# Operand loads with outermost dimension 16 and 64, and Y stored once per third of the channels

## What was changed

The operand loads gt and yt read the same bytes with the two outer loops of the source exchanged, so the outermost dimension becomes 16 and 64 where it was 8 and 2, and the partitions hold the rows in another order; the weights of the projection are laid out to match. Y is stored once per third, in rows of 16 x 33 elements, where it was stored in two halves with rows of 8 x 33; one semaphore counts the stores in place of two, and the store of every third is issued in the second part of the first block of the next quarter of a body.

```diff
-            def y_store(n, k, half):
-                sp.wait_ge(ylo, filt_no(n, k + 1, 4 * half + 4))
+            def y_store(n, k):
+                sp.wait_ge(ylo, filt_no(n, k + 1, 8))
                 sp.sem_inc(issued, 1)
                 for h in range(2):
-                    sp.dma_start(dram(a["Y1"], (n % RING) * Y1N + k * C * Y1W + 1 + (16 * h + 8 * half + 1) * TP,
-                                      [[Y1W, C], [HID * Y1W, 32], [1, HALF // 2]]),
-                                 view(y[:], half * (HALF // 2), [[HALF, 32], [1, HALF // 2]], C, C * h)).then_inc(y_out[half], 16)
+                    sp.dma_start(dram(a["Y1"], (n % RING) * Y1N + k * C * Y1W + 1 + (16 * h + 1) * TP,
+                                      [[Y1W, C], [HID * Y1W, 32], [1, HALF]]),
+                                 view(y[:], 0, [[HALF, 32], [1, HALF]], C, C * h)).then_inc(y_out, 16)
...
             def tiles(n, G):
                 until(sp, cv, (n * NG + G - 2) * UNITS)
-                for half in range(2):
-                    sp.wait_ge(y_out[half], (n * KC + G // 8 + 1) * 32)
+                sp.wait_ge(y_out, (n * KC + G // 8 + 1) * 32)
...
                 sp.dma_start(gt[k][:], dram(a["Gd"], (n % RING) * GDN + k * P * 32 * GW + at * 32 * GW,
-                                            [[512 * GW, 8], [2 * GW, 16], [1, 2 * GW]])).then_inc(d_in[k], 16)
+                                            [[2 * GW, 16], [512 * GW, 8], [1, 2 * GW]])).then_inc(d_in[k], 16)
                 sp.dma_start(yt[k][:], dram(a["Y1"], (n % RING) * Y1N + at * 2 * HID * Y1W + k * C * Y1W + 1 + TP,
-                                            [[HID * Y1W, 2], [Y1W, C], [1, 32 * TP]])).then_inc(d_in[k], 16)
+                                            [[Y1W, C], [HID * Y1W, 2], [1, 32 * TP]])).then_inc(d_in[k], 16)
...
-                        if h == 0 and sub == 1:
-                            if w == 0 and tr == 0:
-                                y_store(n, 1, 1)
-                            elif tr == 1 and F and has_front:
-                                y_store(fn, F - 1, 0)
-                            elif tr == 0 and w != 2 and (w == 1 or after):
-                                y_store(*((n, 2) if w == 1 else (n + 1, 0)), 1)
+                        if h == tr == 0 and sub == 1:
+                            if w < 2:
+                                y_store(n, w + 1)
+                            elif w == 3 and after:
+                                y_store(n + 1, 0)
...
             def unfold_high(n, F, s):
                 act.wait_ge(freed, slot_no(n, F, s) + 1)
-                until(act, y_out[s // 4], (n * KC + F - 1) * 32)
+                until(act, y_out, (n * KC + F - 1) * 32)
...
-    d["w1c"] = w1.reshape(KC, C)[:, p % C].T
+    d["w1c"] = w1.reshape(KC, C)[:, p // 2].T
...
-    d["w3"] = np.concatenate([wx, wx])
-    d["wg"] = wg.transpose(2, 0, 3, 1, 4).reshape(P, KC, C)
+    d["w3"] = np.repeat(wx, 2, 0)
+    d["wg"] = wg.transpose(0, 3, 2, 1, 4).reshape(P, KC, C)
```

More of the change, by code:

```diff
@@ L630, in stage2 @@
         ylo = sem("y_lo")
-        y_out = [sem(f"y_stored{b}") for b in range(2)]
+        y_out = sem("y_stored")
         c_in = [sem(f"tiles_in{b}") for b in range(3)]
@@ L816, in _ @@
                 x_load(0, qq)
-            for k in range(2):
-                for half in range(2 - k):
-                    y_store(0, k, half)
+            y_store(0, 0)
             for G in range(2):
```

## The computation

```python
def _L1_conv_ref(x, w_in, fft_w, w1, w3, w5, w_out):
    x = _conv(x, w_in, 0, 1)                    # 64 -> 192 channels
    xp = ...                                    # patches of 16 x 16
    xf = jnp.fft.rfft2(xp.astype(jnp.float32)) * fft_w
    xp = jnp.fft.irfft2(xf, s=(P, P))
    x = ...                                     # back to rows: this is Y below
    x1 = _conv(x, w1, 0, c)
    x3 = _conv(x, w3, 1, c)                     # depthwise 3 x 3
    x5 = _conv(x, w5, 2, c)                     # depthwise 5 x 5
    g = jax.nn.gelu(x1, approximate=False)
    out = _conv(jnp.concatenate([g * x3, g * x5, x1], axis=1), w_out, 0, 1)
    return out

x = x + _L0_conv_ref(_gn(x), L0_conv_gates)
x = x + _L1_conv_ref(_gn(x), L1_conv_w_in, ...)
```

## Where the time went without the edit

| | before |
|---|---|
| median of 3 runs | 13595.78 us (13591.34 to 13631.33) |
| profiled execution | 13601.37 us, span 13599.3 us |
| TensorE matmul / weight load | 8996.4 us (66%) / 4847.9 us (36%) |
| VectorE, ScalarE, GpSimd | 5359.2 us (39%), 3763.5 us (28%), 3599.5 us (26%) |
| DMA | 1491694 packets, 1915.94 MB, mean 141 GB/s, hardware queue 55.6% of 16 engines' span |
| mean granted TensorE clock | 0.818 of full speed |

### Profiler output for the unedited kernel

How to read it: one execution, slowest core, us unless ns; L and a number is a source line. 1 busy time by engine, 2 the same in 40 slices (tenths; PEclk the granted TensorE clock), 3 DMA queues, 4 the chain that set the end, 5 groups by cost and what they waited for, 6 DMA issues and landing times.

```text
span 13599.3 us, 191789 instructions
## 1 busy us (share of the span) xinstructions
PE 8996.4 (66%) x68304; PEld 4847.9 (36%) x68304; DVE 5359.2 (39%) x7025; ACT 3763.5 (28%) x5412; POOL 3599.5 (26%) x2637
## 2 busy tenths in 40 slices
PE   3999999386656666666666666666666666666542
PEld 1444444353333333333333333333333333333210
DVE  2222222275444444444444444444444444444310
ACT  0111100253333333233333333333333333333210
POOL 1211211153232223222322322222322223222210
PEclk6999999698888787878887888787878888888765
DMA  8555553255555555555555555555556555556543
GB/s 74 90 96 94 91 99 62 49 147 158 156 161 157 158 161 161 154 160 159 159 158 160 160 158 161 157 159 157 161 157 162 156 159 156 162 157 162 156 130 102
DMA packets 1491694, 1915.94 MB, mean 141 GB/s; under 512 B 88513, under 2 KB 1138241, under 8 KB 1482497
## 3 DMA queue, kind: packets, MB, share of 16 engines
q1 hardware_dynamic: 1490816, 1904.55, 55.6%
HBM read 1130.35 MB, written 774.05 MB: 140 GB/s over the span
## 4 chain that ended last, share of the span: by engine, by line
issue 50%; POOL 17%; SPq 9%; DMA 2%; PE 2%; DVE 2%; ACT 1%; POOLq 0%; DVEq 0%; ACTq 0%
POOL gs L853 10%; POOL y L848 5%; POOL xn L842 2%; SPq L744 2%; DMA yt<-Y 2%; SPq L757 2%; SPq L738 2%; SPq L759 1%; SPq L766 1%; SPq L773 1%; PE dw L1164 1%; SPq L729 1%; PE front L1123 0%; DVE cw L987 0%; PE front L1133 0%
## 5 line engine op out<-in xcount | busy, mean ns | idle before, releaser
L1164 PE MATMUL dw<-ct,cw 128*128 128x363 f16 x18432 | 3600.8, 348 | 0.0
L853 POOL TENSOR_TENSOR gs<-g,gs 128x1090 f16<-128x1090 f32 x768 | 1778.6, 2316 | 5304.8 <-ACT gs L929 5304.8
L1179 PE MATMUL pd<-yt,c_W 128*64 128x512 f16 x3072 | 648.2, 511 | 3090.0 <-DMA yt<-Y 3090.0
L1164 PEld LDWEIGHTS dw<-ct,cw 128*128 128x128 f16 x18432 | 1803.7, 105 | 1672.9 <-issue 766.4
L1038 DVE TENSOR_TENSOR g<-dw,g 128x363 f32<-128x363 f32 x2304 | 1210.6, 531 | 2875.9 <-PE dw L1164 2366.2
L554 PE MATMUL psC<-xn,c_Wc 128*128 (+1 forms) x9216 | 2042.0, 384 | 133.3 <-DVE img L493 89.6
L923 ACT ACTIVATE g<-mid,c_w1g 128x363 f32<-128x363 f32 x2304 | 1171.8, 558 | 3155.6 <-PE mid L1149 3109.4
L848 POOL TENSOR_TENSOR y<-unfolded,y 128x512 f16<-128x512 f32 x768 | 1025.2, 1358 | 2208.6 <-ACT y L917 2208.6
L929 ACT ACTIVATE gs<-g 128x1090 f16<-128x1090 f32 x768 | 853.0, 1111 | 1857.4 <-DVE g L1038 1033.5
L554 PEld LDWEIGHTS psC<-xn,c_Wc 128*128 128x128 f16 x9216 | 902.4, 98 | 1261.4 <-issue 133.5
L1179 PEld LDWEIGHTS pd<-yt,c_W 128*64 128x64 f16 x3072 | 125.1, 123 | 3395.8 <-DMA yt<-Y 3071.1
(11 more groups left out here) (98 smaller groups left out, 5839.4 us busy)
## 6 DMA issues: line engine op xcount, KB each, us to landing
Gd<-gs SPq DMA_DIRECT2D x768, 545.0 KB, 14.0
gt<-Gd SPq DMA_DIRECT2D x768, 545.0 KB
ct<-Y SPq DMA_DIRECT2D x384, 562.0 KB, 18.5
Y<-y SPq DMA_DIRECT2D x192, 1056.0 KB, 16.4
yt<-Y SPq DMA_DIRECT2D x768, 264.0 KB
img<-in_x SPq DMA_DIRECT2D x32, 2048.0 KB, 24.4
raw<-in_x SPq DMA_DIRECT2D x64, 1024.0 KB, 18.1
xs<-img SPq DMA_DIRECT2D x32, 2048.0 KB, 18.9
```

What stands on the lines that cost most here:

```text
L853: nc.gpsimd.tensor_tensor(gs[S % 3][:, 1], g[S % 2][:], gs[S % 3][:, 0], ALU.subtract).then_inc(glo, 1)
L1164: last = nc.tensor.matmul(dw[:, b, 0:NB], cw[S % 3][:, wi, q, :], view(ct[G % 3][:], s * Y1W + b * NB + (q // 2) * TP + q % 2, [[1, NB]]), ...
L1179: nc.tensor.matmul(pd[C * h:C * h + C, :], a["W3"][:, wi, k, :], view(yt[k][:], 16 * h * TP, [[TP, 16], [1, 32]]), start=(k == 0 and wi == ...
```

## A guess before measuring

The prediction took operand transfers on few DMA engines to set the pace; with them spread, 3130 + 14 x 540 (middle bodies) + 400 (last body) + 200 (tail) = 11290 us. It predicted 11250 us, range 10650 to 11950.

## Timing with the edit

New time over old: 0.7717, so faster.

The changed kernel takes 10505.37 us (median of 4 runs, 10493.04 to 10507.36) against 13609.28 us for the kernel before in the same comparison: a ratio of 0.7717, 95% interval 0.7702 to 0.7732, 3104 us less. The profiled execution's span is 10505.3 us, at a mean granted TensorE clock of 0.892 for 0.818.

A forecast was written before the change was run, and what follows sets the result against it.

The forecast's parts named there:

- The pace was set by the operand loads, on few engines: Steady part: operand transfers, outermost 8 and 2, occupy few of 16 DMA engines and hold up everything queued behind them.
- The tail (the projection steps behind the last body) falls to 200 us: After the last body: 48 projection steps fall from 10.4 us to some 4 us each, 200 us in all.
- A middle body (the work on one image, 14 of them between the first and the last) costs 540 us: Each of 14 middle bodies: 500 us with projections, slower clock and contention, plus 40 us for Y's stores.
- the 100 us that the sum charged a body: Middle body: 70 us of projections plus some slower clock and contention, taking the first body's 400 us to 500.
- the sum of 11290 us: Whole kernel: 3130 + 14 x 540 + 400 for the last body + 200 for the tail.
- The 400: Each body: the first body's 400 us, which projects nothing and loads no operands, taken as the base.
- The 70 + 30: Middle body: 48 projections of 1.47 us, 70 us; with some slower clock and contention, 400 us becomes 500.
- The 40: Each body: ScalarE waits twice for a whole store of Y to land, perhaps 20 us each, 40 us.
- The way to slower: Whole kernel: yt waits come from total traffic and stay; 30 exposed stores add 990 us, 14580 us; slower 0.03.

## Looking back

### Why the prediction had the cause right and the size wrong

The main cause: the operand loads gt and yt sat on few DMA engines, and the change spreads them. With their outermost dimensions changed and nothing else, the kernel went from 13624 to 10009 us; with Y's store changed and nothing else, it went to 13692 us. The changed kernel has both, 10505 us.

**The pace was set by the operand loads, on few engines: right.** Before, the DMA engines were busy 58% in the mean, and still TensorE sat idle 3090 us until yt came. That pair of numbers is the sign to read: a mean over 16 engines says nothing of the fullest one. With yt alone spread the kernel took 10626 us, with gt alone 12696 us, though gt has twice the bytes: by its outermost dimension, an estimate, yt split 2 ways put 132 KB on an engine each step, gt in 8 put 68 KB. Reading yt in the old partition order, by two transfers of 64 rows each, with gt spread, kept the gain (10111 us), so the order of yt's rows has no part in it.

**The tail (the projection steps behind the last body) falls to 200 us: nearly right.** It fell from 482 to 224 us, now at a DMA share of 1.00.

**A middle body (the work on one image, 14 of them between the first and the last) costs 540 us: wrong, it takes 481 us.** The step that failed is the 100 us that the sum charged a body for the projections, a slower clock and contention. 14 bodies at 59 us make 826 us, and the sum of 11290 us missed by 785 (the last body is 34 us shorter than its 400, the tail 24 us longer, and the first body ends 50 us later than the sum had it, which had put no wait for the late store there). The sum for a body was 400 for its work without projection, 70 for the projections, 30 for a slower clock and contention, and 40 for the waits for Y's store. Within the changed kernel, a middle body is only 37 us longer than the first one, which projects nothing but has the store's waits (481 against 444 us, where the sum had 540 against 440). Term by term, with the kernel that has the operand loads alone in between:

- The 400 was 392, the first body of the kernel with the operand loads alone.
- The 70 + 30 was 60: in that kernel a middle body takes 452 us. The 70 was 48 steps at 1.47 us, the sum of two groups of matmuls that overlap (1.30 us from start to end); the projections' matmuls kept TensorE busy for 65 us of that body, 1.36 us a step, and its busy time as a whole rose by 55 us, from 323 in the first body to 378; its idle time stayed about as it was (69 and 73 us). The 30 wasn't there: the granted clock was 0.94 in the first body and 0.93 in the middle ones, and in the changed kernel 0.89 and 0.90. Before, it was 0.81 in the middle, with TensorE busy for 449 of 700 us; the allowance carried that into a kernel in which most of that wait was gone.
- The 40 was 29 (481 for 452 us), though the waits are longer than thought, 26.3 us each and 52 us a body. In the first body they cost all of that, 444 for 392 us. In a middle body the rest, outside the waits, is 23 us shorter than with the operand loads alone. With the store at the same point in short rows the waits were 32.8 us each, 66 us a body, and the body took 504 us, 52 more than 452. So the rows of double length gave 23 us back, some 14 of them as shorter waits. What shortens the rest of a middle body is not shown; its DMA engines, busy 0.97 of it with the operand loads alone, are at 0.83 in the changed kernel.

**The way to slower (14580 us: the waits for yt come from total traffic and stay, and the waits for whole stores of Y come on top): neither half held beside the old loads.** The waits for yt were not due to total traffic, or spreading the loads would not have taken them from 3090 to 302.5 us. And a store that is waited for cost almost nothing beside the old loads: with the store changed alone ScalarE stood 1081 us, and the kernel lost 0.5%. Operand loads went on during those waits, as their packets show; that this backlog is what hid the waits is the likely reading. With the loads spread, the late store cost 5%, 10505 us for 10009.

**The store's part in the change is a loss.** With the operand loads alone the kernel takes 10009 us, with the store as well 10505 us, 496 us more: 856 us by the late store in short rows (10865), less 360 us by the long rows and the two issues a store that they save.

### What to carry to other kernels

Where one load is waited for while the mean DMA share is far from full, look at the outermost dimension of that load before its bytes: a small transfer split two ways can set the pace of the whole queue, and exchanging two loops of the access pattern removes that for the price of a relabelled weight matrix. What a wait costs depends on what goes on behind it: the same store that cost 0.5% beside a backlog cost 5% once the backlog was gone, so two changes tried together should also be timed one by one.

When a bottleneck is taken away, build the new time from a stretch that ran without it, and take that stretch's clock too; an allowance copied from the crowded stretch brings the old bottleneck back into the sum. And where two rows of a timeline overlap, take the step from its first start to its last end, and not the sum of the rows.

### What the hardware showed beyond that

- Packets of 528 bytes (Y's store in half rows) took 44 ns in the mean while the loads sat on few engines, 60 to 63 ns once both were spread; packets of 1056 bytes took 75 to 77 ns either way. With the operand loads alone the 24576 short packets of a body take 24576 x 59.6 ns / 16 = 92 us on an engine in the mean, the 12288 long ones of the changed kernel 12288 x 75.5 / 16 = 58 us. In packet time longer rows gain more under spread loads than the trace before let one read (2 x 63 - 75 = 51 ns for 1056 bytes, where 2 x 44 - 77 left 11). In the length of a body they gave 23 us in the middle and 20 us in the first body, which loads no operands.
- With the operand loads alone the DMA engines are busy 0.97 of a middle body at 236 GB/s, with no compute engine busier than TensorE's 378 of 451 us; the changed kernel, with its two waits a body, has 0.83 at 223 GB/s.
